# The 52 edge steps whose rows SyncE fetched one by one are gathered by GpSimd again

## The edit

SyncE issues no single-row transfers, the buffers `GP` and their semaphores are gone, and so is SyncE's wait for the row addresses before its first store. The 26 steps of each phase that it served are no longer in `FETCHED`, so they are in `GORD`, the list of steps that GpSimd gathers: 1364 gathers become 1390 in phase 0, and 1411 become 1437 in phase 1. ScalarE's 51 steps and TensorE's quads stay as they were.

```diff
-SB = 36
-NGP = 2
-
-
-def sync_step(phase, m):
-
-    b = (P * (m + 1) + SB - 1) // SB + 1
-    return [t for t in range(T * b + 8, T * b + 12) if (phase, t) not in AAT and (phase or t not in XAT)][0]
-
-
-ROWS_SP = [(phase, sync_step(phase, m)) for phase in range(2) for m in range(26)]
-NRP = 26
-PAIR = {pt: m for m, pt in enumerate(ROWS_SP)}
...
-FETCHED = set(ROWA) | set(ROWS_SP)
+FETCHED = set(ROWA)
 GORD = [(0, t) for t in SEQ if (0, t) not in PAT and (0, t) not in FETCHED] + \
     [(1, t) for t in range(TS) if (1, t) not in PAT and (1, t) not in FETCHED]
...
-        GP = sb("GP", [P, NGP, D])
...
                 all_done(sp, (s_fst, s_hst)[phase], NGR)
-                if phase == 0:
-                    sp.wait_ge(s_ix, 1)
...
-                    fetch_rows(phase, b)
...
-            def fetch_rows(phase, b):
-
-                for q in range(SB * b, min(SB * (b + 1), P * NRP)):
-                    k, p = phase * NRP + q // P, q % P
-                    if p == 0 and k >= NGP:
-                        ph, before = ROWS_SP[k - NGP]
-                        sp.wait_ge(s_mul, ph * TS + before + 1)
-                    if p % RL == 0:
-                        ahead[:] = [sp.alloc_register(f"prow{k}_{p + r}") for r in range(RL)]
-                        sp.load(ahead, IX[len(ROWA) + k:len(ROWA) + k + 1, p:p + RL])
-                    at = sp.snap(ahead[p % RL], donate=True)
-                    sp.dma_start(GP[p:p + 1, k % NGP, :].bitcast(U8),
-                                 flat[phase][bass.ds(at, 4 * D)].rearrange("(a d) -> a d", a=1))\
-                        .then_inc(s_prow[k % NGP], 16)
...
-                elif (phase, t) in PAIR:
-                    k = PAIR[phase, t]
-                    act.wait_ge(s_prow[k % NGP], 16 * P * (k // NGP + 1))
-                    v = GP[:, k % NGP, :]
```

More of the change, by code:

```diff
@@ L90 @@
 AAT = {pt: m for m, pt in enumerate(ROWA)}
-SB = 36
-NGP = 2
-def sync_step(phase, m):
-    b = (P * (m + 1) + SB - 1) // SB + 1
-    return [t for t in range(T * b + 8, T * b + 12) if (phase, t) not in AAT and (phase or t not in XAT)][0]
-ROWS_SP = [(phase, sync_step(phase, m)) for phase in range(2) for m in range(26)]
-NRP = 26
-PAIR = {pt: m for m, pt in enumerate(ROWS_SP)}
 ORDER = [{t: n for n, t in enumerate(steps)} for steps in STEPS]
-assert all(t < TS and pt not in PAT for pt in ROWA + ROWS_SP for t in pt[1:])
-FETCHED = set(ROWA) | set(ROWS_SP)
+assert all(t < TS and pt not in PAT for pt in ROWA for t in pt[1:])
+FETCHED = set(ROWA)
 GORD = [(0, t) for t in SEQ if (0, t) not in PAT and (0, t) not in FETCHED] + \
@@ L343, in build @@
         s_arow = [sem(f"s_arow{i}") for i in range(NGS)]
-        s_prow = [sem(f"s_prow{i}") for i in range(NGP)]
         s_ixl = sem("s_ixl")
@@ L543, in store_blocks @@
                 sp.dma_start(tab[:, r[LAST]:TS, :], SR[phase][:, (NB - 1) % NS, LAST:len(r), 0:w]).then_inc(s_tail, 16)
-            ahead = []
-            def fetch_rows(phase, b):
-                for q in range(SB * b, min(SB * (b + 1), P * NRP)):
-                    k, p = phase * NRP + q // P, q % P
-                    if p == 0 and k >= NGP:
-                        ph, before = ROWS_SP[k - NGP]
-                        sp.wait_ge(s_mul, ph * TS + before + 1)
-                    if p % RL == 0:
-                        ahead[:] = [sp.alloc_register(f"prow{k}_{p + r}") for r in range(RL)]
-                        sp.load(ahead, IX[len(ROWA) + k:len(ROWA) + k + 1, p:p + RL])
-                    at = sp.snap(ahead[p % RL], donate=True)
-                    sp.dma_start(GP[p:p + 1, k % NGP, :].bitcast(U8),
-                                 flat[phase][bass.ds(at, 4 * D)].rearrange("(a d) -> a d", a=1))\
-                        .then_inc(s_prow[k % NGP], 16)
             def load_nodes(g):
@@ L1412 @@
     srcq = np.stack([srcs[:, list(quad_steps(u))].T.reshape(-1) for u in range(QN)])
-    srcr = filled(np.stack([srcs[:, t] for _, t in ROWA + ROWS_SP]), 0, P, 0)
+    srcr = filled(np.stack([srcs[:, t] for _, t in ROWA]), 0, P, 0)
     given = [filled(x, 0, NP, 0), srcs[:, order], srcq, srcr, dstx, filled(edge_weight, 0, EP, 0),
```

## What the kernel has to compute

```python
h = jnp.maximum(_layernorm(x, axis=-1), 0.0)
# in the layer, on h:
feat = jax.nn.relu(node_features @ W_pool + b_pool)
msg = feat[src] * w[:, None]
neigh = jax.ops.segment_max(msg, dst, num_segments=N)
neigh = jnp.where(deg[:, None] > 0, neigh, 0.0)
rst = node_features @ W1_self + neigh @ W1_neigh + b1
...
h = jax.nn.relu(rst)
msg2 = h[src] * w[:, None]
neigh2 = jax.ops.segment_sum(msg2, dst, num_segments=N) / jnp.maximum(deg, 1.0)[:, None]
out = jax.nn.relu(h @ W2_self + neigh2 @ W2_neigh + b2)
```

## Baseline

| | before |
|---|---|
| median of 3 runs | 3911.37 us (3908.43 to 3911.72) |
| profiled execution | 3906.9 us, span 3905.2 us |
| PE busy | 3334.8 us (85%) |
| DVE busy | 3003.0 us (77%) |
| POOL busy | 2906.8 us (74%), 3075 instructions |
| ACT busy | 1434.2 us (37%) |
| rows by SyncE | 2 x 3328 transfers of 0.5 KB |
| rows by ScalarE | 3200 + 3328 transfers of 0.5 KB |

### Its profile

How to read it: one execution, slowest core, us unless ns; L and a number is a source line. 1 busy time by engine, 2 the same in 40 slices (tenths; PEclk the granted TensorE clock), 3 DMA queues, 4 the chain that set the end, 5 groups by cost and what they waited for, 6 DMA issues and landing times.

```text
span 3905.2 us, 78059 instructions
## 1 busy us (share of the span) xinstructions
PE 3334.8 (85%) x15531; PEld 1713.1 (44%) x15531; DVE 3003.0 (77%) x6733; ACT 1434.2 (37%) x4020; POOL 2906.8 (74%) x3075
## 2 busy tenths in 40 slices
PE   4356764499999999997668999999999999999956
PEld 3254442244444445443323444444444444444424
DVE  6577886688888888887557788888888888888855
ACT  5345553333333333333553333333333333333321
POOL 7777776677777777777767777777777777777776
PEclk8665665699999999998788999999999999999977
DMA  7455333344444444343543444444444444444357
GB/s 204 132 165 145 118 120 112 109 126 124 116 123 125 115 117 122 113 124 117 143 113 114 129 119 128 127 126 128 126 131 123 128 126 122 132 120 134 113 154 195
DMA packets 295498, 503.29 MB, mean 129 GB/s; under 512 B 70564, under 2 KB 212644, under 8 KB 270180
## 3 DMA queue, kind: packets, MB, share of 16 engines
q1 hardware_dynamic: 184068, 294.22, 22.4%
q0 software_dynamic: 97888, 200.72, 21.4%
q10 hardware_dynamic: 13056, 3.37, 0.7%
HBM read 260.17 MB, written 237.86 MB: 128 GB/s over the span
## 4 chain that ended last, share of the span: by engine, by line
PE 32%; ACTq 19%; DMA 9%; issue 8%; POOL 7%; DVE 4%; ACT 4%; DVEq 3%; SPq 3%; POOLq 0%
ACTq L735 14%; DMA G<-h_tab,SRC 7%; ACTq L750 5%; PE pM L1258 5%; PE pM L1259 5%; PE pM L1260 5%; POOL G L640 4%; PE pR L1259 3%; PE pR L1258 3%; PE pR L1260 3%; POOL U L640 3%; DVEq L977 3%; PE pH L1232 3%; SPq L558 2%; DVE S L983 2%
## 5 line engine op out<-in xcount | busy, mean ns | idle before, releaser
L640 POOL DMA_INDIRECT G<-h_tab,SRC x1411 | 1334.8, 946 | 444.8 <-issue 287.7
L640 POOL DMA_INDIRECT G<-feat_tab,SRC x1364 | 1297.0, 951 | 446.1 <-issue 278.2
L776 ACT ACTIVATE pM<-G,EW 128x128 f32<-128x128 f32 x1440 | 533.1, 371 | 1087.6 <-issue 800.9
L1061 DVE TENSOR_SCALAR CP<-pH,kcode 128x1024 bf16<-128x1024 bf16 x1225 | 912.5, 745 | 3.1 <-PE pM L1260 0.4
L776 ACT ACTIVATE pT<-G,EW 128x128 f32<-128x128 f32 x1335 | 492.0, 370 | 885.4 <-issue 628.4
L1061 DVE TENSOR_SCALAR U<-pR,kcode 128x1024 bf16<-128x1024 bf16 x735 | 548.0, 746 | 16.5 <-PE pM L1260 6.6
L1258 PE MATMUL pC<-CP,A 128*128 128x512 bf16 x1274 | 484.5, 380 | 12.5 <-DVE CP L1061 12.0
L1232 PE MATMUL pH<-CP 128*128 128x98 bf16 x1563 | 298.8, 359 | 221.0 <-DVE CP L999 220.8
L1259 PE MATMUL pC<-CP,A 128*128 128x512 bf16 x1274 | 484.2, 380 | 0.0
L1258 PE MATMUL pM<-CP,A 128*128 128x512 bf16 x1176 | 446.6, 380 | 8.3 <-DVE CP L1061 8.0
L1259 PE MATMUL pM<-CP,A 128*128 128x512 bf16 x1176 | 446.3, 380 | 0.0
(11 more groups left out here) (203 smaller groups left out, 4126.6 us busy)
## 6 DMA issues: line engine op xcount, KB each, us to landing
scan<-S SPq DMA_DIRECT2D x97, 1032.0 KB
scan<-S SPq DMA_DIRECT2D x97, 1024.0 KB
GP<-feat_tab SPq DMA_DIRECT2D x3328, 0.5 KB
GA<-h_tab ACTq DMA_DIRECT2D x3328, 0.5 KB
GP<-h_tab SPq DMA_DIRECT2D x3328, 0.5 KB
GA<-feat_tab ACTq DMA_DIRECT2D x3200, 0.5 KB
G<-h_tab,SRC POOLq DMA_INDIRECT x1411
G<-feat_tab,SRC POOLq DMA_INDIRECT x1364
```

The lines of the kernel that those rows point to most:

```text
L640: pool.indirect_dma_start(out=dst, out_offset=None, in_=table, in_offset=bass.IndirectOffsetOnAxis(ap=idx, axis=0)).then_inc(s, 16)
L776: act.activation(scaled(t), v, ACT.Copy, scale=EW[:, t:t + 1]).then_inc(s_mul, 1)
L1061: dve.tensor_scalar(HOT[phase][:, k % NHOT, :], sources(phase).bitcast(BF16), kcode[:, j:j + 1], None, ALU.is_equal).then_inc(s_o2, 1)
```

## Forecast, written ahead of the run

GpSimd's gather issue rate was taken to bound the edge loops: 65.1 us for 26 more gathers a loop, less 13.5 given back, +51.6, less a few: +50 us, so 3961 us, 8 times in 10 between 3948 and 3977.

## Measured

New time over old: 1.0084, so slower.

| | before | after |
|---|---|---|
| median of 8 runs each | 3909.85 us (3908.04 to 3911.72) | 3943.85 us (3939.87 to 3945.47) |
| ratio, 95% interval | | 1.0084 (1.0073 to 1.0095) |
| profiled execution | 3906.9 us, span 3905.2 us | 3934.22 us, span 3932.5 us |
| POOL busy | 2906.8 us (74%) | 2949.1 us (75%) |
| PE / DVE busy | 85% / 77% | 85% / 76% |

The kernel is slower by 34.0 us (28.5 to 37.1 by the interval), where 50 were forecast (3961 us, range 3948 to 3977). The profiled execution of after is some 10 us faster than its median, so the two traces differ by 27 us only.

A forecast was written before the change was run, and what follows sets the result against it.

The forecast's parts named there:

- The main cause of the slowdown: Edge loops: GpSimd's gather issue rate binds, one per 1.2515 us; 26 more gathers a loop cost 65.1 us in all.
- The step that failed: Loop 1: GpSimd's 13.8 us wait, behind ScalarE's for a SyncE row buffer, goes; 13.5 us back, less a few more.
- all the shortfall that it saw: Loop 1, 300 to 900 us: 457 gathers where 479 would fit, 27.5 us, the 13.5 included.
- price in loop 2: Loop 2: 26 more GpSimd gathers at 1.2515 us each, 32.5 us, which nothing else can hide.
- price in loop 1: Loop 1: 26 more GpSimd gathers at 1.2515 us each, 32.5 us before anything given back.
- given back in loop 1: Loop 1: 13.5 us from the removed late-fetch wait, and a few more; up to 14 us more possible.
- The rival: Both loops: 6656 fewer transfers cut gather pitch 2% to about 1.228 us, some 65 us, ending about 3898; faster: 0.03.

## Looking back

### Why the prediction was right in direction and too high in size

**The main cause of the slowdown was right.** GpSimd's instruction rate bounds the edge loops: one gather every 1.25 us. In loop 2 the 26 returned gathers cost that and nothing came back: with the change made in loop 2 alone the kernel took 3935.10 us against 3903.37 us, +31.7 us, where 26 x 1.25 = 32.5. That the profile calls GpSimd 74% busy is no objection: 0.95 us of each 1.25 is the record and 0.30 is a gap that stands behind every gather, the same whether the view calls it "issue" or names ScalarE. With TensorE at 85% and VectorE at 77%, the shares alone would have pointed elsewhere. The Trainium skill ("Perfetto Trace Analysis", Identifying the Most-Contended Engine) takes the busy share of GpSimd as a fair measure of how close it is to its limit (of TensorE's it warns); here the 74% was not, since the engine with the third share set the pace.

**The step that failed is the size of what comes back in loop 1.** The prediction put it at 13.5 us, the one long wait on a row of SyncE, and a few more, about 15 in all; up to 14 us more it called possible and left out of the sum. The runs showed some 32: with the change made in loop 1 alone the kernel took 3903.51 us, no different from before, so the full price of 32.5 us was given back there. With SyncE's row fetching only started at its 11th step of loop 1, 33.3 us came back for 10 gathers more (3882.60 us). Had the prediction counted all the shortfall that it saw, 27.5 us, its sum would have been +37.6 us. The terms:

| term | forecast | measured |
|---|---|---|
| price in loop 2 | +32.5 us | +31.7 us |
| price in loop 1 | +32.5 us | +32.5 us (by the pitch; 16 of the 26 gathers alone measured 20.9 us) |
| given back in loop 1 | 13.5 us and a few more | 32.4 us (by difference) |
| sum | +50 us | +34.0 us (the halves: +31.8 us) |

**The profile had the right number.** Between 300 and 900 us the kernel before had 457 gathers and 169.1 us of idle time ahead of them. With the usual gap of 0.305 us (219.9 us behind the 720 gathers of the full stretch from 900 to 1800 us) the 457 account for 139.4 us; the other 29.7 us were real waits, nearly all of what was to come back. The prediction saw the same shortfall as missing gathers (27.5 us), but counted only the wait that stood out by its length, 13.8 us. ScalarE waited four times for SyncE's rows, 28.2 us in all, the longest 13.4 us. The next longest, 9.7 us until 595 us, reached GpSimd as this one and a few small ones behind it:

```profile
596.37 0.95 POOL L640 DMA_INDIRECT G<-feat_tab,SRC  x1 [7.25 <-ACT pT L776]
```

Together with the 13.8 us these are some 22 of the 29.7 us. The other 7 are ten waits of at most 1.7 us each between 436 and 550 us, where ScalarE waited only 1.6 us for SyncE's rows and VectorE not at all for its stores. They are gone in every run in which SyncE fetched no rows in this stretch; what passed them on stays open.

**Why those waits were there.** SyncE's queue was full: 36 single rows with the loads of their addresses, and one store, took it 16.9 us on average (376 to 714 us), while the same blocks, of whose steps a fifth need no gather, ran at 15.4 us once it fetched nothing. It was the slowest engine of that stretch, and an engine that the busy table does not list. The Trainium skill ("Perfetto Trace Analysis", What "DMA-bound" means) says that a kernel can be bound by the sequencer that issues DMAs, whose track is then solid with DMA records; this trace agrees as to the bound, with stores at 596.85 and 613.29 us and 36 rows filling the time between, but the track is not solid: each DMA record is 0.23 us of the 0.44 us that a row took. Giving the same rows one block of slack more made the kernel only 10.0 us faster (3893.35 us) and moved the waits to the stores behind them in the queue (VectorE's from 21.9 to 64.2 us); GpSimd still had 23.3 of its 30.1 us of real waits in loop 1. So it is the rate and not the deadline. After 900 us, where a block takes GpSimd longer, SyncE keeps up (it waits 29.6 us for results to store until 1700 us, where it had waited 0.4 us between 310 and 860), and there its fetches are a plain gain.

**The rival was rightly held to be small.** The pitch of a gather did not fall when 6656 transfers left the queues: 1199 gathers between 2200 and 3700 us before, 1202 after, while the share of the DMA engines fell from 0.45 to 0.40. 1202 were also counted there where SyncE's rows of loop 2 were still fetched (the change in loop 1 alone), and 1200 where they were not (loop 2 alone), so these 0.2% do not come from the change. 1201 were counted where SyncE fetched all its rows, one block later. Over 2827 gathers 0.2% are 7 us, so two traces can differ by that much whatever the change does.

**Open:** about 2 us between the sum of the halves (31.8) and the whole (34.0), which lie inside the intervals. Also open: the 7 us of small waits above, and why the load of 16 addresses, usually 1.3 us, took 3.3 us or more at every fourth block.

### What to carry to other kernels

To price work that is moved off an engine, ask stage by stage whether that helper kept up; this one earned its 1.25 us a step in loop 2 and lost all of it in one fast stretch of loop 1. The best of the kernels run here let the helper begin only after that stretch: 20.8 us faster than before. Read real waiting of a pipelined engine as its idle time less the number of instructions times the usual gap, over the stage, and not by the longest wait: that gave 29.7 us here, where the longest wait gave 13.5. A queue that also carries stores passes its lag on to whoever waits for those, so more slack for the rows alone does not cure it.

### What the hardware showed that was not expected

- A gather of 128 rows held GpSimd for 1.25 us (0.95 in the record, 0.30 after it) from 200 us on: at 0.36 to 0.45 DMA share and at a granted TensorE clock from 0.5 to 1.0 of full speed alike (80 or 81 in 100 us in each slice once nothing kept it waiting). Only between 114 and 200 us did single records reach 3.9 us (3.8 after the change). The Trainium skill ("Perfetto Trace Analysis", Optimization Strategy) takes a gap that repeats as a possible sign of too few buffers; here the gap of 0.30 us stood behind gathers that waited on nobody just as behind the others.
- SyncE needs 0.41 to 0.45 us for a one-row transfer with its address in a register (14.68 to 16.07 us for 36, loads of the addresses within), though the record of one DMA is 0.23 us. That is about 55 us for the 128 rows of a step, against 1.25 us of GpSimd: cheap only as long as the queue has nothing else to be on time for.
- Where SyncE's queue seems to stand for 3 to 4 us every fourth block (578.27 + 0.36 to 582.08 us, for one), it loads the next 16 addresses into registers. The view of that line, over the whole run:

```profile
L556 SPq TENSOR_LOAD <-IX x416: 1137/1272/3585, 112.0 to 3677.1; - x139
```

The 45 of these loads between 376 and 714 us took 68 us, a fifth of SyncE's time there. A timeline that counts only engine work and DMA issues shows such a queue as free.
